# Cross-attention keys: inverse square root from ln, exp and a Newton step, maximum subtraction on GpSimd, and 12 key tiles of a batch spread over 15 steps, begun 3 steps early

**Profiler page.** One profiled execution on the slowest core, in us unless ns is written; L12 is line 12 of the kernel. 1 busy time (PEld: TensorE's weight loads), 2 busy tenths in 40 slices (PEclk: granted clock), 3 DMA queues, 4 the chain that ended last, 5 costly groups with the idle time before them and its releaser, 6 DMA issues.

```text
span 3285.3 us, 58559 instructions
## 1 busy us (share of the span) xinstructions
PE 2797.7 (85%) x17450; PEld 1801.0 (55%) x17450; DVE 2154.8 (66%) x3176; ACT 1791.6 (55%) x4930; POOL 1829.4 (56%) x982
## 2 busy tenths in 40 slices
PE   6888799999998999999978875778888888888887
PEld 5655565555555555565545763544544445454544
DVE  4344688888888888888862443336766767676643
ACT  2233676777777777777720111127777777676511
POOL 0022577777777777777731003237767777676400
PEclk8788999999999999999987775669999999999889
DMA  3001000000000000000001000000000000000100
GB/s 120 0 0 28 10 20 20 19 17 19 19 19 13 16 19 19 19 19 19 10 28 40 0 0 2 0 22 18 16 16 14 18 14 16 16 16 4 50 0 11
DMA packets 50865, 59.81 MB, mean 18 GB/s; under 512 B 4613, under 2 KB 48073, under 8 KB 49609
## 3 DMA queue, kind: packets, MB, share of 16 engines
q1 hardware_dynamic: 50632, 57.02, 5.8%
HBM read 56.09 MB, written 0.92 MB: 17 GB/s over the span
## 4 chain that ended last, share of the span: by engine, by line
PE 56%; DVE 21%; issue 11%; ACT 8%; POOL 3%; DVEq 1%; DMA 0%; SPq 0%; ACTq 0%; POOLq 0%
PE PS L692 7%; PE PS L632 6%; PE PS L729 5%; PE PS L634 5%; PE PS L633 5%; PE PS L566 5%; PE PS L543 3%; DVE big L1614 3%; DVE big L1586 3%; DVE big L1691 3%; PE PS L745 2%; ACT scrap L1157 2%; PE PS L1044 2%; DVE big L1602 2%; PE PS L683 2%
## 5 line engine op out<-in xcount | busy, mean ns | idle before, releaser
L2083 POOL TENSOR_TENSOR rkr<-ssr,nhalf 125x16 f32<-125x16 f32 x192 | 651.6, 3406 | 229.4 <-DVE ssr L1674 227.7
L2062 POOL TENSOR_TENSOR rkr<-vek,nhalf 125x16 f32<-125x16 f32 x192 | 597.3, 3111 | 16.0
L632 PE MATMUL PS<-w_hi,c_hi 128*125 128x512 f32 x960 | 495.1, 516 | 66.3 <-ACTq L1162 25.8
L1157 ACT ACTIVATE scrap<-PS 125x128 f32<-125x128 f32 x1280 | 354.1, 277 | 147.3 <-PE PS L634 113.2
L1602 DVE TENSOR_TENSOR big<-big 125x896 f32<-125x896 f32 (+1 forms) x352 | 385.3, 1095 | 65.8 <-ACT big L1190 59.8
L1217 ACT ACTIVATE big<-big 125x896 f32<-125x896 f32 (+1 forms) x384 | 363.3, 946 | 98.1 <-POOL big L2076 83.5
L1574 DVE TENSOR_REDUCE ssr<-big 125x4 f32<-125x512 f32 x448 | 298.9, 681 | 178.3 <-ACT big L1151 174.2
L633 PE MATMUL PS<-w_lo,c_hi 128*125 128x512 f32 x960 | 383.1, 399 | 0.0
L634 PE MATMUL PS<-w_hi,c_lo 128*125 128x512 f32 x960 | 383.0, 399 | 0.0
L729 PE MATMUL PS<-big 125*128 125x448 f32 x768 | 334.5, 560 | 33.9 <-ACT big L1217 33.3
L2076 POOL TENSOR_TENSOR big<-big 125x672 f32<-125x672 f32 x192 | 345.9, 1804 | 15.5 <-ACT big L1227 15.5
(11 more groups left out here) (228 smaller groups left out, 4940.1 us busy)
## 6 DMA issues: line engine op xcount, KB each, us to landing
big<-in_ctxT_dram SPq DMA_DIRECT2D x128, 187.5 KB, 2.4
big<-in_ctx_dram SPq DMA_DIRECT2D x64, 187.5 KB
big<-in_w_dram SPq DMA_DIRECT2D x1, 2560.0 KB, 9.1
big<-in_wq_x_dram SPq DMA_DIRECT2D x1, 2048.0 KB, 8.0
big<-in_wo_x_dram SPq DMA_DIRECT2D x1, 2048.0 KB, 17.0
big<-in_factors_dram SPq DMA_DIRECT2D x1, 2048.0 KB, 7.7
big<-in_w_dram SPq DMA_DIRECT2D x1, 1280.0 KB, 11.0
big<-in_wkT_x_dram SPq DMA_DIRECT2D x1, 1024.0 KB, 10.6
```

What stands on the lines that cost most here:

```text
L632: pe.matmul(out, l_hi, r_hi, start=True, stop=False)
L1157: ins = act.activation(scrap[0:CR, :], PS[0:CR, n % 2, h * XD:(h + 1) * XD], ACT.Square, accum_out=ssr[0:CR, t % 2, 4 * n + h:4 * n + h + 1])
L2062: pool.tensor_tensor(rkr[0:CR, t % 6, :], vek[0:CR, t % 2, :], nhalf[0:CR, 0:H], ALU.pow)\
L2083: pool.tensor_tensor(rkr[0:n_rows, t % 6, :], ssr[0:n_rows, t % 2, :], nhalf[0:n_rows, 0:H], ALU.pow)\
```

**Old kernel.**

- median of 3 runs: 3307.27 us
- the profiled execution: 3288.06 us
- its span: 3285.3 us
- mean granted TensorE clock: 0.912
- PE busy: 2797.7 us, 85%
- DVE busy: 2154.8 us, 66%
- ACT busy: 1791.6 us, 55%
- POOL busy: 1829.4 us, 56%

**Reference program.**

```python
HD = 16; SCALE = HD ** (-0.5); EPS = 1e-6            # 16 heads
def _ln(t, w, b):
    m = mean(t, -1); v = var(t, -1)
    return (t - m) * rsqrt(v + EPS) * w + b
q = _ln((x @ Wq + bq).reshape(b, s1, H, HD), qn_w, qn_b)
kv = concatenate([y_main @ Wk + bk, y_main @ Wv + bv], -1)
k = _ln(kv[..., :HD], kn_w, kn_b)
s = einsum('bhqd,bhkd->bhqk', q, k) * SCALE
ctx = einsum('bhqk,bhkd->bhqd', softmax(s), v)
```

**Patch.** Nine parts, all in the second layer's cross-attention: the subtraction of the maximum moves to GpSimd (DIFF); ScalarE's Ln and Exp(-0.5 x) with one Newton step on VectorE stand in for the power on GpSimd; VectorE scales the keys straight from PSUM, and ScalarE's copy of them goes; VectorE moves the transposed keys to keyT; the keys' bias is one matmul, not two; key tile t belongs to step t * 15 // 12 - 3 (steps -3, -2, -1, 0, 2, 3, 4, 5, 7, 8, 9, 10), so the first three tiles of batch b + 1 are made in steps 12 to 14 of batch b; a tile is transposed one step later, not two; the ring of transposed keys has 6 tiles, not 3; and the ones-matmul of the maxima is issued earlier in step 1. Iteration -1 is added ahead of the first batch.

```diff
-DIFF = (4 * S, W * 2)
+DIFF = (4 * S, 0)
+LEAD = 3
+KT_RING = 6
+def key_step(t):
+    return t * (CT + LAG) // CT - LEAD
+def keys_at(u, stage, ahead, d=0):
+    now = [(0, t) for t in range(CT) if stage and key_step(t) + d == u]
+    return now + [(1, t) for t in range(CT) if ahead and key_step(t) + d == u - CT - LAG]
...
# TensorE, keys_1
+                wait(pe, dve_k1n, k - 2)
...
-                pe.matmul(PS[0:n_rows, bank, 0:D], ones_r[:, 0:n_rows], b_hi, start=False, stop=True, skip_group_check=True)
-                pe.matmul(PS[0:n_rows, bank, 0:D], ones_r[:, 0:n_rows], b_lo, start=False, stop=True, skip_group_check=True)\
+                pe.matmul(PS[0:n_rows, bank, 0:D], b_sel[:, 0:n_rows], b_rows, start=False, stop=True, skip_group_check=True)\
...
# TensorE, cross_attention
+                        if X == 1:
+                            for n, t in keys_at(u, stage, ahead):
+                                keys_1(b + n, t)
+                        if X == 1 and u == 1 and before:
+                            to_all_partitions(dve_diag, u0 - 1, pe_mb)
...
-                        if stage and X == 1 and 2 <= u < CT + 2:
-                            keys_1T(b, u - 2)
+                        if X == 1:
+                            for n, t in keys_at(u, stage, ahead, 1):
+                                keys_1T(b + n, t)
...
# ScalarE
-                act.copy(centred(t)[0:n_rows, :], PS[0:n_rows, bank, 0:D]).then_inc(act_k1c.sem, 1)
...
-            def keys_T(b, t):
...
+            def key_rsqrt(b, t):
+                n_rows = rows_in(1, t)
+                wait(act, dve_k1ss, b * CT + t)
+                wait(act, dve_k1n, b * CT + t - 2)
+                act.activation(lnk[0:n_rows, t % 2, :], ssr[0:n_rows, t % 2, :], ACT.Ln).then_inc(act_k1l.sem, 1)
+                wait(act, act_k1l, b * CT + t)
+                act.activation(rkr[0:n_rows, t % 2, :], lnk[0:n_rows, t % 2, :], ACT.Exp, scale=-0.5).then_inc(act_k1r.sem, 1)
...
                         if before and EXP + 1 - X <= u < CT + EXP:
                             probabilities(X, b - 1, u - EXP, (XD, HD)[X] ** -0.5)
+                        if X == 1:
+                            for n, t in keys_at(u, stage, ahead):
+                                key_rsqrt(b + n, t)
...
+            act.preload_act_table_set("natural_log_exp_and_others")
             cross_attention(1)
+            act.preload_act_table_set("exp_and_others")
...
# VectorE
+            def key_newton(b, t):
+                k = b * CT + t
+                n_rows = rows_in(1, t)
+                v, y, z = ssr[0:n_rows, t % 2, :], rkr[0:n_rows, t % 2, :], vek[0:n_rows, t % 2, :]
+                wait(dve, act_k1r, k)
+                dve.tensor_tensor(z, y, y, ALU.mult).then_inc(dve_k1w.sem, 1)
+                dve.wait_ge(dve_k1w.sem, dve_k1w.done(k) - 2)
+                dve.scalar_tensor_tensor(z, z, -0.5, v, ALU.mult, ALU.mult).then_inc(dve_k1w.sem, 1)
+                dve.wait_ge(dve_k1w.sem, dve_k1w.done(k) - 1)
+                dve.scalar_tensor_tensor(y, z, 1.5, y, ALU.add, ALU.mult).then_inc(dve_k1w.sem, 1)
...
+                dve.tensor_tensor(centred(t)[0:n_rows, :].rearrange("p (h d) -> p h d", h=H),
+                                  PS[0:n_rows, t % 2, 0:D].rearrange("p (h d) -> p h d", h=H),
+                                  spread(rkr[0:n_rows, t % 2, :], n_rows, HD), ALU.mult).then_inc(dve_k1n.sem, 1)
+            def keys_T(b, t):
...
+                wait(dve, pe_sx, B * CT + b * CT + t - KT_RING)
+                dve.tensor_scalar(key_tile(t)[:, :, 0:n_rows], PS[:, 5, 0:KC * CR].rearrange("p (m r) -> p m r", m=KC)[:, :, 0:n_rows],
+                                  lncol[:, 2:3], lncol[:, 3:4], ALU.mult, ALU.add).then_inc(dve_k1T.sem, 1)
...
+                        if X == 1 and u > 0:
+                            for n, t in keys_at(u, stage, ahead):
+                                key_sums(b + n, t)
+                        if stage and X == 1 and u > LAG:
+                            running_maximum(X, b, u - LAG - 1)
+                        if X == 1:
+                            for n, t in keys_at(u, stage, ahead):
+                                key_newton(b + n, t)
+                                normal_keys(b + n, t)
+                            for n, t in keys_at(u, stage, ahead, 1):
+                                keys_T(b + n, t)
-                        if before and 0 <= u - LESS < CT:
+                        if X == 0 and before and 0 <= u - LESS < CT:
                             less_maximum(X, b - 1, u - LESS)
...
# GpSimd
-                pool.tensor_tensor(rkr[0:n_rows, t % 6, :], ssr[0:n_rows, t % 2, :], nhalf[0:n_rows, 0:H], ALU.pow)\
-                    .then_inc(pool_k1r.sem, 1)
...
-                        if X == 1 and stage and u < CT:
-                            key_norms_1(b, u)
-                        if X == 0 and before and 0 <= u - LESS < CT:
+                        if before and 0 <= u - LESS < CT:
                             less_maximum(X, b - 1, u - LESS)
```

More of the change, by code:

```diff
@@ L162, in build @@
         q_hi, q_lo = (sb(n, [P, 2, W], F32R) for n in ("q_hi", "q_lo"))
-        b_hi, b_lo = (w[0:1, 2 * D:3 * D] for w in (w_hi, w_lo))
-        ones_r = w_hi[0:1, 3 * D:3 * D + P]
-        keyT = sb("keyT", [P, 3, KC, CR])
+        b_rows = w_hi[0:64, 2 * D:3 * D]
+        b_sel = w_hi[0:64, 3 * D:3 * D + P]
+        keyT = sb("keyT", [P, 4, KC, CR])
         bk_x1 = sb("bk_x1", [P, D])
@@ L314, in build, with key_tile @@
         wop_x1 = [wop_a[:, 0], wop_a[:, 1], wop_a[:, 2], bk_x1[:, :]]
+        kt_rest = [xT[:, :, :, :].rearrange("p g k r -> p (g k r)"), sqr.rearrange("p a n -> p (a n)")[:, 3 * D:4 * D]]
+        def key_tile(t):
+            n = t % KT_RING
+            return keyT[:, n] if n < 4 else kt_rest[n - 4][:, 0:KC * CR].rearrange("p (m r) -> p m r", m=KC)
         def value_tile(odd, t):
@@ L323, in build @@
         ssr = sb("ssr", [P, 2, H])
+        lnk = sb("lnk", [P, 2, H])
         vek = sb("vek", [P, 2, H])
@@ L392, in build @@
         act_q1, dve_q1m, dve_kmd, pool_yd = step("act_q1"), step("dve_q1m", 4), step("dve_kmd", 4), step("pool_yd")
-        pe_k1, act_k1c, act_k1s, dve_k1ss = step("pe_k1"), step("act_k1c"), step("act_k1s"), step("dve_k1ss")
-        pool_k1v, pool_k1r, dve_k1n, pe_k1T, act_k1T = (
-            step("pool_k1v"), step("pool_k1r"), step("dve_k1n"), step("pe_k1T"), step("act_k1T"))
+        pe_k1, act_k1s, dve_k1ss, act_k1l, act_k1r = (
+            step("pe_k1"), step("act_k1s"), step("dve_k1ss"), step("act_k1l"), step("act_k1r"))
+        dve_k1w, dve_k1n, pe_k1T, dve_k1T = step("dve_k1w", 3), step("dve_k1n"), step("pe_k1T"), step("dve_k1T")
         act_v, pe_zs, dve_zr = step("act_v"), step("pe_zs"), step("dve_zr")
@@ L680, in keys_1T @@
                 wait(pe, dve_k1n, b * CT + t)
-                wait(pe, act_k1T, b * CT + t - 1)
+                wait(pe, dve_k1T, b * CT + t - 1)
                 for m in range(KC):
@@ L688, in scores_1 @@
                 n_rows = rows_in(1, t)
-                wait(pe, act_k1T, b * CT + t)
+                wait(pe, dve_k1T, b * CT + t)
                 wait(pe, act_t, b * CT + t - 1)
                 for m in range(2):
-                    ins = pe.matmul(PS[0:n_rows, 2 + m, 0:W], keyT[:, t % 3, m, 0:n_rows], Qall[:, b, m, :],
+                    ins = pe.matmul(PS[0:n_rows, 2 + m, 0:W], key_tile(t)[:, m, 0:n_rows], Qall[:, b, m, :],
                                     start=True, stop=True)
@@ L757, in cross_attention, with iteration @@
             def cross_attention(X):
-                def iteration(b, stage, before, sums, odd=0):
+                def iteration(b, stage, before, sums, ahead, odd=0):
                     u0 = X * B + b
                     for u in range(CT + LAG):
[L762 to L766, removed]
+                        if X == 0 and stage and u < CT:
+                            keys(b, u, 0)
+                        if X == 1:
[3 more added lines that the diff above has]
+                            to_all_partitions(dve_diag, u0 - 1, pe_mb)
                         if before and PV <= u < CT + PV:
@@ L782, in iteration @@
                             maxima_T(u0 - 1)
-                        if u == 1 and before:
+                        if X == 0 and u == 1 and before:
                             to_all_partitions(dve_diag, u0 - 1, pe_mb)
@@ L794, in iteration @@
                             sums_to_heads(b - 2)
-                iteration(0, True, False, False, 0)
-                iteration(1, True, True, False, 1)
+                if X == 1:
+                    iteration(-1, False, False, False, True, 1)
+                iteration(0, True, False, False, True, 0)
+                iteration(1, True, True, False, True, 1)
                 if X == 0:
                     with pe.Fori(2, B) as b:
-                        iteration(b, True, True, True)
```

(61 more changed lines are left out.)

**Estimate beforehand.** TensorE was taken to bound the middle of a batch and a chain of waits its turn. Gain 4.9 - 0.7 = 4.2 us a batch, times 16 = 67, less about 5 lead-in: 3245 us from 3307, between 3198 and 3295.

**Effect.** Change in run time: +6.6%.

The changed kernel takes 3520.45 us (median of 4 runs, 3512.99 to 3523.17) against 3303.98 us for the kernel before (4 runs, 3292.22 to 3307.34). The ratio is 1.0658, with a 95% interval of 1.0625 to 1.0691: 6.6% slower, about 216 us. The profiled execution has a span of 3521.4 us and a mean granted TensorE clock of 0.878 (before: 3285.3 us, 0.912).

The account below looks back on a forecast made before the run.

Parts of the forecast that it names:

- TensorE bounds the middle of a batch and a chain of waits the turn: Second layer's cross-attention: TensorE busy throughout, scores 3.52 us apart; then 16.4 us of waits before the next batch's first score.
- the scores of twelve tiles would start within 36.4 us instead of 41.3: Middle of a batch: nine intervals with a key tile at 3.4 us, two without at 2.4, plus one us; 4.9 saved.
- GpSimd's subtraction takes 2.41 us and so fits a 3.4 us step: Each tile's moved subtraction: about 2.41 us on GpSimd against 1.08 on VectorE, fitting a 3.4 us step.
- VectorE gains three small operations, each at most about 0.42 us: VectorE per tile: loses 1.08 us, gains these and the transposed keys' copy; load grows a little, stays below a step.
- The turn: Between batches: 1.3 us longer from GpSimd's slower subtraction, perhaps half given back by a key tile less; 0.7 us net.
- The lead-in ahead of the first batch: Extra start-up ahead of the first batch, about 5 us taken once from the 67 us saved.
- the forecast of 62 us off: Whole kernel: 4.2 us a batch times 16, 67 us, less about 5 for the lead-in; 3245 us from 3307.
- The rival that the prediction priced: VectorE's in-order key chain sets 4.0 us steps; batch 1.2 us longer, kernel about 3326 us; slower by over 0.5%: 0.11.

**Why the prediction was wrong.**

The main cause of the 216 us is contention for SBUF between GpSimd and VectorE. With the subtraction moved, GpSimd runs a batch's 12 subtractions without a gap, 25.2 us, and a VectorE operation that reads two operands from SBUF then takes up to one whole subtraction: the three Newton operations (small multiplications on 125 x 16 elements that refine the inverse square root) up to 2.0 us each instead of 0.17. They depend on each other and sit in the key chain, and the run meets those of three key tiles in each batch. So TensorE waits twice a batch for the scaled keys, up to 5.1 and up to 7.6 us, 182 us in all, and works at the lower clock for a few microseconds behind the stall (score matmuls of 3.19 us instead of 1.67). With 840 of the 896 columns of the subtraction left out and all else unchanged, the kernel took 3259.09 us (ratio 0.9894 to the kernel before) instead of 3520.45 (1.0658). With only one operand of each Newton operation put into PSUM and the subtraction still whole on GpSimd, it took 3379.59 us (1.0222). That run prices the hold-up of the three small operations at two thirds of the loss. What is left of GpSimd's price was not taken apart by a run. There the context split was held up (1099 ns instead of 540) and so was the running maximum (1346 instead of 1083), and the first subtraction of a batch, 2.1 us, lies in the turn.

Point by point:

- That TensorE bounds the middle of a batch and a chain of waits the turn was right for the kernel before (TensorE busy for 750 of 871 us between the first scores and the last), and for the changed kernel once GpSimd's long subtractions are gone (732 of 821 us). In the changed kernel TensorE is busy for 790 of 1073 us.
- That the scores of twelve tiles would start within 36.4 us instead of 41.3 was right as to 36.4: 36.6 us were measured in most batches with 840 of the 896 columns left out. But 41.3 was read from one batch; the mean before is 40.4, so the gain was 3.9 us and not 4.9. In the changed kernel it is 47.2 us, since the first tiles of a batch fall into GpSimd's run.
- That GpSimd's subtraction takes 2.41 us and so fits a 3.4 us step is the step that failed. Its length was even a little less (2.14 us mean). But the prediction priced what it does to VectorE at nothing, without a reason, and took it that GpSimd would keep to the steps. GpSimd has no wait that holds it to one, the 12 run in one piece of 25.2 us, and with that run as good as gone the kernel takes 261 us less.
- That VectorE gains three small operations, each at most about 0.42 us, failed for the same reason: 0.411, 0.625 and 0.627 us on the mean, and 2.0 inside GpSimd's run. The bound came from a 256-column operation of the kernel before, which ran beside a different GpSimd operation, the power, and that one held nothing up.
- The turn, from a batch's last scores to the next one's first, was to grow by 0.7 us. It grew from 15.4 to 22.0 us on the mean of 15 batches: Newton operations of two key tiles lie in it under GpSimd's run.
- The lead-in ahead of the first batch was put at about 5 us. By the profiled executions the time from the stage's first keys to its first scores grew by 8.4 us. Another 15 us went ahead of the stage, in the first layer, which no term of the sum had; their cause stays open. With 840 of the 896 columns left out the batches were 3.0 us shorter than before, and the kernel still only about 35 us faster (ratio 0.9894): even without the contention the forecast of 62 us off was too high, though the time, 3259.09 us, lies in its range.
- The rival that the prediction priced, that VectorE sets the step at about 4.0 us and the kernel ends near 3326 us, named the right engine for a wrong reason. Where VectorE kept the subtraction and GpSimd did nothing, its load seems to have set the steps (12 tiles in 44.1 us, VectorE busy for 100 of 122 us; 3364.58 us, ratio 1.0173). In the changed kernel, without the subtraction, it was held up rather than loaded.

Moving the subtraction was aimed at a real load, then: with it on VectorE the new kernel is 1.7% slower than the kernel before, too (about 18 of those 57 us lie in the first layer), so neither of the two places pays as it stands. A subtraction that is whole and free of this contention was not tried. The spread order alone, 12 key tiles over 15 steps, gave 42 us, give or take 13, with the subtraction on VectorE (3392.33 us with the tiles in order, ratios 1.0301 and 1.0173), and nothing measurable with it on GpSimd (3376.04 and 3379.59 us, overlapping intervals).

One run stays open. Holding the subtractions back to one a step left the time at 3528.31 us, with the first Newton operation now the long one (641 ns mean): the exp that released GpSimd comes right ahead of it in ScalarE's order. It was run once. Whether another release point would do better was not tried.

**What to carry to other kernels.**

Before work moves to GpSimd, list what VectorE does at the same time and count the operations with two SBUF operands: each can cost one whole GpSimd operation, as the 0.17 us ones did here, and dependent ones pay one after the other. Ask also what holds the moved work back; without a wait it runs as one block as soon as its input is there. Here keeping one operand in PSUM made the small operations on the critical chain safe. The sign to look for is a group's mean far above its median. And read a period from the mean of many batches: the one that this forecast rested on was 2 us longer than the mean, half of what it hoped to gain.

**What the runs showed of the hardware.**

- A VectorE tensor_tensor or scalar_tensor_tensor of 125 x 16 takes 0.17 us, and up to 2.0 us beside GpSimd's 125 x 896 subtractions. GpSimd hardly loses by it: 12 in 25.2 us, 2.10 each. In the rows from 2709.04 to 2715.13 VectorE gets in one such operation for each of GpSimd's.
- With one operand in PSUM the same operations are never held up (at most 183 ns), and neither are the scaling from PSUM (424 ns mean) and the reduction with one SBUF input (at most 438 ns).
- A copy from SBUF to SBUF of 125 x 896 on VectorE, one input only, is held up as well: 2118 ns mean, 618 with the subtraction on VectorE and GpSimd idle.
- GpSimd's power on 125 x 16, 3.4 us long with two SBUF operands and busy for 609 of 850 us in the kernel before, did not hold up VectorE's two-operand operations: none of the 190 subtractions of 125 x 896 took over 1.11 us, and 123 of them started while a power ran. How long GpSimd streams seems to count, not how long its instruction lasts; no run took this apart.
- Ln and Exp of 125 x 16 alternate on ScalarE at 0.20 to 0.23 us each. The trace has one table load ahead of the stage and one behind it (1.28 us each), and none between.
- After TensorE idled for 7.4 us its granted clock was 0.50 (1.2 GHz) from 2716 to 2720 us, and four score matmuls took 3.19 us instead of 1.67.
